# Input normalisation and transposes moved into the opening of the memory attention, with changed orders at chunk borders

**Profile.** How to read it: one execution, slowest core, us unless ns; L and a number is a source line. 1 busy time by engine, 2 the same in 40 slices (tenths; PEclk the granted TensorE clock), 3 DMA queues, 4 the chain that set the end, 5 groups by cost and what they waited for, 6 DMA issues and landing times. The chain is left out here.

```text
span 1763.4 us, 40246 instructions
## 1 busy us (share of the span) xinstructions
PE 1572.6 (89%) x14992; PEld 1178.8 (67%) x14992; DVE 1021.2 (58%) x2188; ACT 1069.2 (61%) x2624; POOL 519.3 (29%) x945
## 2 busy tenths in 40 slices
PE   2899999999999999998399995699899999989886
PEld 2788888888888888887378784343333333438775
DVE  5555566556555566555245534767778888624442
ACT  2766677667766777766244432156767778874332
POOL 2232333333333333232353220132222411134222
PEclk9999999999999999999699996568989999999998
DMA  6100001000100000000502144402120000000000
GB/s 227 46 5 4 1 14 41 5 3 10 43 5 4 4 10 5 5 3 5 173 1 79 66 152 164 151 2 61 50 61 2 2 2 1 2 10 1 13 13 24
DMA packets 47900, 64.86 MB, mean 37 GB/s; under 512 B 6240, under 2 KB 29568, under 8 KB 47232
## 3 DMA queue, kind: packets, MB, share of 16 engines
q1 hardware_dynamic: 39648, 51.20, 8.7%
q10 hardware_dynamic: 8096, 11.54, 2.1%
HBM read 41.47 MB, written 20.99 MB: 35 GB/s over the span
## 5 line engine op out<-in xcount | busy, mean ns | idle before, releaser
L2020 ACT ACTIVATE att_probs<-att_keyed_ps 128x512 f32<-128x512 f32 (+3 forms) x640 | 306.5, 532 | 139.3 <-PE att_keyed_ps L1921 124.3
L2029 DVE TENSOR_REDUCE att_maxima<-att_rows_ps 128x2 f32<-128x1024 f32 (+3 forms) x320 | 334.5, 1063 | 86.0 <-PE att_rows_ps L1906 45.9
L1940 PE MATMUL att_out_ps<-att_probs,values_v_ones 128*32 128x256 f32 (+1 forms) x2304 | 186.0, 396 | 3.5 <-ACT att_out_t L2003 3.1
L534 POOL TENSOR_TENSOR mem_v_rest<-mem_v,mem_beta_rest 128x512 f32<-128x512 f32 x64 | 82.0, 1282 | 303.4 <-DVE mem_probs L917 286.1
L559 POOL TENSOR_TENSOR mem_weighted_memory<-mem_from_memory,mem_beta 128x512 f32<-128x512 f32 x64 | 81.6, 1275 | 235.6 <-ACT mem_from_memory L776 235.6
L900 DVE TENSOR_TENSOR mem_memory<-mem_memory,mem_rows_ps 128x258 f32<-128x258 f32 x120 | 45.4, 420 | 144.5 <-PE mem_rows_ps L653 144.5
L828 ACT ACTIVATE mem_probs_t<-mem_turn_ps 128x256 f32<-128x256 f32 x64 | 24.4, 382 | 156.9 <-PE mem_turn_ps L722 156.9
L1940 PEld LDWEIGHTS att_out_ps<-att_probs,values_v_ones 128*32 128x32 f32 x2304 | 47.0, 111 | 77.7 <-ACT att_probs L2020 47.8
L896 DVE TENSOR_TENSOR mem_memory<-mem_memory,mem_rows_ps 128x516 f32<-128x516 f32 x64 | 44.3, 692 | 92.5 <-PE mem_rows_ps L653 92.5
L653 PE MATMUL mem_rows_ps<-mem_neg_delta,mem_sigma_k 64*128 64x129 f32 x1024 | 91.6, 297 | 3.0 <-DVE mem_att L924 1.9
L816 ACT ACTIVATE mem_probs<-mem_probs,mem_neg_max 128x64 f32<-128x64 f32 x256 | 86.0, 337 | 2.1
(11 more groups left out here) (329 smaller groups left out, 4665.9 us busy)
## 6 DMA issues: line engine op xcount, KB each, us to landing
q_parts<-front_parts SPq DMA_DIRECT2D x24, 256.0 KB
stacks_k_rest<-k_parts SPq DMA_DIRECT2D x24, 256.0 KB, 9.5
k_parts<-front_parts SPq DMA_DIRECT2D x18, 256.0 KB
stacks_q_odd<-q_parts ACTq DMA_DIRECT2D x16, 256.0 KB, 4.7
in_x<-L_attn_x SPq DMA_DIRECT2D x4, 512.0 KB, 5.6
raw_k<-L_attn_Wk SPq DMA_DIRECT2D x4, 512.0 KB, 4.5
raw_q<-L_attn_Wq SPq DMA_DIRECT2D x4, 512.0 KB, 5.3
raw_v<-L_attn_Wv SPq DMA_DIRECT2D x4, 512.0 KB, 6.3
```

Source lines behind the costliest of these rows:

```text
L534: pool.tensor_tensor(v_rest[b][:, p], v[b][:, p], beta_rest[:], ALU.mult).then_inc(v_rest_ready.sem, 1)
L1940: last = pe.matmul(out_ps[2 * HD * i:2 * HD * (i + 1), low:high], v_ones.weights(kb, side * PAIRS1 + 2 * g + hp), probs[:, s % 3, hp, side ...
L2020: act.activation(probs[:, s % 3, i // SIDES, i % SIDES, off:CHUNK], keyed_ps[:, (G * s + i) % 3, off:CHUNK], ACT.Exp, scale=HD ** -0.5).th ...
L2029: dve.reduce_max(maxima[:, :, hp, r, kc], rows_ps[:, place_of["rows", 2 * t + hp] % 2, :, 0:width], AX_X).then_inc(rows_read, 1)
```

**Starting point.**

| | us |
|---|---|
| median of 3 runs | 1773.41 (1770.62 to 1774.63) |
| the profiled execution: its time | 1765.06 |
| its span in the trace | 1763.4 |
| TensorE busy | 1572.6 (89% of the span) |
| VectorE busy | 1021.2 (58%) |
| ScalarE busy | 1069.2 (61%) |
| GpSimd busy | 519.3 (29%) |

**Task.**

```python
def step(carry, seg):            # 16 heads of 128, one segment of 64 tokens
    mem, z = carry
    sigma_q = elu(qq) + 1.0
    att_dot = softmax(where(causal, qq @ kk.T / sqrt(128), -inf)) @ vv
    att_mem = sigma_q @ mem / (sigma_q @ z)
    sigma_k = elu(kk) + 1.0
    delta = vv - sigma_k @ mem / (sigma_k @ z)
    mem_new = mem + sigma_k.T @ delta
    z_new = z + sigma_k.sum(-2)
    att = beta * att_mem + (1.0 - beta) * att_dot
    return (mem_new, z_new), att.reshape(SEG, H * DV) @ Wo
...
x = x + layernorm(memory_attention(layernorm(x)))
x = x + layernorm(ffn0(layernorm(x)))      # (silu(x@Wg) * (x@Wu)) @ Wd, 1024 hidden
x = x + layernorm(attention1(layernorm(x)))
x = x + layernorm(ffn1(layernorm(x)))      # the same form, integer weights with scales
```

**Change tried.** The input norm is no longer a stage of its own. Its loads, statistics, transposes and splits stand in the opening of the memory attention: chunk 0 goes ahead of the first units, chunks 1 to 3 between them. GpSimd computes the reciprocal deviation (as a power) where ScalarE computed a square root; the transposes go to the psum tile rows_ps. The output weights are loaded and split in four pieces, and their low parts are computed by GpSimd in the first four pairs. Within the memory attention, the pairs of the middle of a group are written out instead of looped; the probabilities are transposed into a half of a psum tile that they share with y alone, sigma_k has two buffers and its transposes stand ahead of the odd update, y is copied earlier, and the odd update of the memory is done by head couples. In the front stage the k and v projections of a chunk move from the end of the next chunk to j = 2 of the one after; post norm and merge of a chunk's output stand together at j = 1, in the back stage too, where the transposes and projection of the attention's output also move ahead.

```diff
-        self.turned = m.ps(name + "_turned", [P, KD, CHUNK])
...
+        sigma_k = [m.sb(f"sigma_k{b}", [P, 2, COUPLES, DH]) for b in range(2)]
...
+        probs_turn_ps = y_ps.rearrange("p (i c) -> p i c", c=P)
...
+        norm, turn = Norm(m, core, "norm"), Turn(m, core, rows_ps)
...
+        updated, memory_ready = Beat(m, "updated", 2), Beat(m, "memory_ready", 1 + COUPLES)
...
-        raw_o = [sigma[b][:].rearrange("p x i t s c -> p (x i t s c)").rearrange("p (j n) -> p j n", n=D) for b in range(2)]
+        raw_o = [v_rest[1][:].rearrange("p h s i d -> p (h s i d)")] + [r[:].rearrange("p k n -> p (k n)") for r in raw]
+        raw_o = [r.rearrange("p (j n) -> p j n", n=D) for r in raw_o]
...
-                with eng.Fori(1, QUADS - 1) as i:
+                for i in range(1, QUADS - 1):
...
             sp.sem_inc(w_loaded.sem, w_loaded.per)
+            load_x(0)
             sp.dma_start(beta_heads[:, 0, :], betas.rearrange("a h b d -> (a h) (b d)")).then_inc(betas_loaded, 16)
+            load_first(0)
+            load_first(1)
+            load_x(1)
+            load_first(2)
+            load_x(2)
+            load_x(3)
...
+            for i in range(3):
+                w_lo.wait(sp, 0, i + 1)
+                load_o(i + 1)
+            sp.wait_ge(ones_ready, 1)
+            fill_spare_rows(sp, ones, q_parts, k_parts, spare_filled)
+            sp.wait_ge(o_lo_ready, O_PIECES)
...
+            norm.pool(pool, 0)
             for h in range(2):
-                for part in range(2):
-                    key_order(h, h, h, part)
-
+                pool.wait_ge(turn.hi_ready, KD)
+                key_order(h, h, h, 0)
+                pool.wait_ge(turn.lo_ready, KD)
+                key_order(h, h, h, 1)
+                norm.pool(pool, h + 1)
             beta_rest_loaded.wait(pool, 0)
-            for p in range(2):
-                weigh_values(0, 0, p)
+            weigh_values(0, 0, 0)
+            norm.pool(pool, CHUNKS - 1)
+            weigh_values(0, 0, 1)
+            pool.wait_ge(turn.lo_ready, KD * CHUNKS)
...
+                if x.n < O_PIECES:
+                    split_o(x.n)
...
             def turn_sigma(n, h, b, p):
 
-                if p == 0:
-                    sigma_ready.wait(pe, h)
-                probs_t_ready.wait_before(pe, n)
+                sigma_ready.wait(pe, h, 2 * p + 1)
+                att_lo_ready.wait_before(pe, n, 2)
...
             def retrieve(x, seg):
                 if seg == EVEN:
-                    memory_ready.wait_before(pe, x.n)
                     from_memory_ready.wait_before(pe, x.n)
                 else:
                     memory_ready.wait(pe, x.n, 1)
                 for i in range(COUPLES):
+                    if seg == EVEN:
+                        memory_ready.wait_before(pe, x.n, COUPLES - i)
...
+            pe.wait_ge(ident_ready, 1)
+            turn.pe_turn(pe, 0)
+            pe.wait_ge(turn.lo_ready, KD)
+            first_unit(0)
+            first_unit(1)
+            turn.pe_turn(pe, 1)
+            for u in (2, 3, 4):
+                first_unit(u)
+            turn.pe_turn(pe, 2)
             score(0, 0, 0, 0)
+            first_unit(5)
             turn_sigma(0, 0, 0, 0)
+            turn.pe_turn(pe, 3)
             pe.wait_ge(memory_reset, 1)
+            pe.wait_ge(turn.lo_ready, KD * CHUNKS)
...
                 probs_ready.wait(pe, x.n)
-                att_lo_ready.wait_before(pe, x.n)
+                if x.slot == 0 and not x.first:
+                    y_copied.wait(pe, x.q - 1)
                 for i in range(COUPLES):
-                    mm = pe.transpose(turn_ps[:, i, :], probs[:, i, :, :].rearrange("p b c -> p (b c)"), core.ident[:])
+                    mm = pe.transpose(probs_turn_ps[:, i, :], probs[:, i, :, :].rearrange("p b c -> p (b c)"), core.ident[:])
                 mm.then_inc(probs_turned.sem, 1)
-                update(x.n, ODD)
                 if x.has_next_pair:
                     turn_sigma(x.n + 1, x.next_h, x.next_b, 1 - x.p)
-                    score(x.n + 1, x.next_h, x.next_b, 1 - x.p, x.q - 1 if x.slot == 0 and not x.first else None)
+                update(x.n, ODD, x.slot)
+                if x.has_next_pair:
+                    score(x.n + 1, x.next_h, x.next_b, 1 - x.p)
...
-            act.wait_ge(o_loaded, 32)
-            for i in range(2):
-                act.activation(o_hi[:, i * (HEADS // 2):(i + 1) * (HEADS // 2), :], raw_o[i], ACT.Copy).then_inc(o_hi_ready, 1)
-            for u in range(UNITS):
+            split_first(0)
+            split_first(1)
+            turn.act_hi(act, 0, 0)
+            split_first(2)
+            unit(0, 0, 0)
+            unit(0, 0, 1)
+            turn.act_hi(act, 1, 1)
+            for u in (2, 3, 4):
                 unit(0, 0, u)
+            turn.act_hi(act, 2, 2)
+            unit(0, 0, 5)
+            turn.act_hi(act, 3, 3)
...
                 if x.slot == 0 and not x.first:
                     copy_y(x.q - 1)
+                if x.n < O_PIECES:
+                    split_o(x.n)
+                probs_turned.wait(act, x.n)
+                act.activation(probs_t[:].rearrange("p i b c -> p (i b c)"), y_ps, ACT.Copy).then_inc(probs_t_ready.sem, 1)
...
-                    for half in range(2):
-                        a = HOME[seg][half]
-                        last = dve.tensor_tensor(memory[:, a], memory[:, a], update_ps[:, half], ALU.subtract)
-                    last.then_inc(memory_ready.sem, 1)
+                    for i in range(COUPLES):
+                        dve.tensor_tensor(memory[:, :, i], memory[:, :, i], update_ps[:, 1::-1, i],
+                                          ALU.subtract).then_inc(memory_ready.sem, 1)
...
+            def normalise_x(c):
+                dve.wait_ge(norm.rstd_ready, c + 1)
+                reach(dve, turn.turned_ready, KD * c)
+                for r in range(R):
+                    last = dve.tensor_scalar(turn.xn[:, r, :], x_tile(c)(r), norm.mean_var[:, r, 0:1], norm.rstd[:, r:r + 1],
+                                             ALU.subtract, ALU.mult)
+                last.then_inc(turn.xn_ready, 1)
...
+            statistics(0)
+            normalise_x(0)
+            split_weights(0, 0)
+            turn.dve_lo(dve, 0, 0)
+            split_weights(0, 1)
+            statistics(1)
+            split_weights(0, 2)
+            normalise_x(1)
+            unit(0, 0, 0)
+            make_betas()
+            unit(0, 0, 1)
+            turn.dve_lo(dve, 1, 1)
+            statistics(2)
+            unit(0, 0, 3)
+            normalise_x(2)
+            unit(0, 0, 4)
+            statistics(3)
+            turn.dve_lo(dve, 2, 2)
             dve.wait_ge(mask_loaded, 16)
-            for u in range(UNITS):
-                unit(0, 0, u)
             score_max(0)
+            normalise_x(3)
+            turn.dve_lo(dve, 3, 3)
...
-            turns += [("ffn", n, FB - 1)] + ([("k", n - 1, 0), ("v", n - 1, 0)] if n else [])
-        turns += [(kind, CHUNKS - 1, 0) for kind in "qkv"]
+            turns += [("ffn", n, j) for j in range(LAG + 1)] + ([("k", n - 2, 0), ("v", n - 2, 0)] if n > 1 else [])
+            turns += [("ffn", n, j) for j in range(LAG + 1, FB - 1)] + ([("q", n - 1, 0)] if n else [])
+            turns += [("ffn", n, FB - 1)]
+        turns += [(kind, CHUNKS - 2, 0) for kind in "kv"] + [(kind, CHUNKS - 1, 0) for kind in "qkv"]
         ffn = Ffn(m, weights, xt, turns)
         turned = Turned(m, core)
...
+                    if j == LAG and n > 1:
+                        project(n - 2, "k")
                     if j >= LAG:
                         ffn.down(pe, n, j - LAG)
                     elif n > 0:
                         ffn.down(pe, n - 1, FB + j - LAG)
+                    if j == LAG and n > 1:
+                        project(n - 2, "v")
...
-                if n > 0:
-                    project(n - 1, "k")
-                    project(n - 1, "v")
             for j in range(FB - LAG, FB):
                 ffn.down(pe, CHUNKS - 1, j)
+            for kind in "kv":
+                project(CHUNKS - 2, kind)
             turn("next", CHUNKS - 1)
...
-                        if j == 1:
+                        if j == LAG - 1:
                             out_1(n - 1)
-                        if j == 2:
                             out_2(n - 1)
+                        if j == LAG:
+                            if n > 1:
+                                split(n - 2, "k")
+                            next_1(n - 1)
+                            if n > 1:
+                                values(n - 2)
...
                     pe.wait_ge(turned.lo_ready, KD * (use("in", n) + 1))
                 for j in range(FB):
                     ffn.gate_up(pe, n, j)
+                    if j == O_AFTER and n + 1 < CHUNKS:
+                        project(n + 1)
                     if j >= LAG:
                         ffn.down(pe, n, j - LAG)
                     elif n > 0:
```

(129 more changed lines are left out.)

52 lines of the change are left out of this document (26 added, 26 removed).

**Effect.** Run time went down by 4.3%.

| | before | after |
|---|---|---|
| median, us | 1773.20 (1770.62 to 1774.63, 4 runs) | 1697.14 (1690.01 to 1705.28, 4 runs) |
| ratio, 95% interval | | 0.9574 (0.9529 to 0.9619) |
| the profiled execution: its time / its span | 1765.06 / 1763.4 | 1697.58 / 1695.9 |

The kernel is faster by 76 us by the medians and by 67.5 us between the two traces. (The traced execution of before was 8 us quicker than its median; the traced one of after stood at its median.)

What follows compares the result with a forecast made beforehand. TensorE, busy for 89% of the span, was taken to bound most of the kernel. Savings of 19 + 10 + 12 + 3 = 44 us off 1773.4 gave about 1729 us, range 1710 to 1752; faster with 0.94.

Steps and rivals of the forecast that it cites:

- The seams between chunks: Front and back stages: two thirds of the down projection's merge waits go, 12 us, plus 3 us at the stage's end.
- The memory attention: Scores' 8.9 us wait for the copy of y gone, 1 us more for reordered transposes and removed loops: 10 us off.
- the copy of y: Memory attention: TensorE's 8.9 us wait before the scores goes with the earlier copy.
- the loops: Memory attention: removing them, together with the reordered transposes, saves 1 us.
- Instruction supply (the way to the other side): Written-out pairs stall TensorE 2 us at each of 24 former loop passes, opening gives nothing: 1796 us; slower had 0.03.
- The opening: Kernel's start: interleaved, it lasts VectorE's work plus the first chunk's 9.1 us latency, some 41 us instead of 60: 19 off.

**Why the prediction was wrong: right places, prices too low.**

The kernel went from 1773.2 to 1697.1 us, ratio 0.9574 (0.9529 to 0.9619), where 1729 us and at the lowest 1710 us were forecast. The direction and the stages that gain were right, the prices were not. The main cause of the outcome: TensorE, the bounding engine, lost its idle stretches in four places, 23.4 us in the opening, 16.7 in the memory attention, 15.2 in the front stage and 16.8 in the back stage, and in the front and back stages the idle time had cost more than its length. Put back alone, the old back stage and the old front stage cost 17 and 13 us, and so did the old order of the opening with 14 us.

- **The seams between chunks (forecast 15 us for front and back, measured 32.0): the step that failed.** The forecast took two thirds of the down projection's waits for the merge of the chunk before (9.1 and 9.6 us) and 3 us at the front stage's end. Three things were missing. First, three quarters of the merge's wait went, not two thirds: 18.7 us fell to 4.8. Second, I left out waits that the reordering touches as well: in the back stage the gate matmuls' wait for the projection's reader (4.5 us) and a wait for the transposed attention output (1.7 us), and at the front stage's end 5.8 us of wait went instead of 3. Third, the clock: behind each of the back stage's three waits of 3.2 us the granted clock fell, and matmuls that start 0.12 us apart at 2.4 GHz started 0.21 us apart at 1.2 GHz. TensorE's busy time for the same matmuls fell by 4.7 us in the front and 4.3 us in the back stage. Together: 23.0 us less of waits and 9.0 us less of busy time make up the 32.0. Runs showed the waits and the clock alike. With the old back stage put back alone the stage took 184.3 us against 167.7; with the old front stage put back alone 215.7 against 200.4. With the old kernel's waits filled by 72 matmuls that nobody needs, the clock of the stage's middle rose from 0.96 to 1.00 and the stage got 3.6 us shorter, although the merge came no earlier. The Trainium skill, "TensorE: Matmul & The Clock Gate", section "What's actually happening", has the same two levels, 1.2 GHz for an idle engine and 2.4 GHz for a busy one; the trace agrees, 0.21 us from one matmul to the next behind the wait and 0.12 us later.
- **Which of the moves did it.** With the merge alone moved to j = 1 the back stage took 177.9 us, so this gave 6.4 us of the 16.6; the other 10.2 us came with the attention output's transposes, projection and statistics moved ahead, which gives TensorE work during the rest of the wait and ends the two smaller waits. The forecast had credited the merge alone. In the front stage the moves were only put back together, so their shares aren't shown.
- **The memory attention (forecast 10 us, measured 16.7): right on the copy of y, wrong on the loops.** The copy's wait of 8.9 us went, as forecast (0.54 us in each of 15 pairs, 8.1 us). The removed loops and the reordered transposes were put at 1 us together, without a reason; the profile showed 2.1 us of "issue" waits on the read of the memory, and 1.5 us of these went with the loops. With the loops of the old kernel written out and nothing else changed, the memory attention got 9.5 us shorter. The price stood in the pairs' periods, which I hadn't compared: 10.6 to 11.4 us in a loop, 10.55 us outside. Both together make 17.6 us; the difference to 16.7 stands at the changes of group, where nine pairs take 1.3 us longer in the changed kernel, and at the end, where one takes 0.4 us less. The new order of transposes and updates within a pair gave nothing measurable elsewhere: the old order reaches 10.55 us too. What it is in a looped body that costs the time was not shown.
- **Instruction supply (the way to the other side): it didn't happen.** The worst case was straight code that stalls TensorE for 2 us at each of 24 former loop passes. There were 8 passes, so the same price would have made 16 us and not 48, and the kernel no slower than before even with an opening that gave nothing. And it didn't stall: straight code was the faster form, and the longest wait for issue in the changed memory attention is 1.6 us, at its first read. The Trainium skill, "Runtime: NRT & Kernel Launch", section "Instruction fetch mechanics", names taken branches, not long straight code, as what stalls the fetch. The trace agrees on the sign, 9.5 us less without loops; the loss didn't show as one stall at the branch but as up to 0.9 us in many pairs, so that branches were its cause is not shown.
- **The opening (forecast 19 us, measured 23.4): right in mechanism, a little low.** The forecast was VectorE's work plus the first chunk's latency, about 41 us; the first read of the memory came at 39.2 us instead of 62.6. With the new stage but the old order (four chunks first, then the units) it came at 53.9 us, so 14.7 us are the interleaving. The forecast used a length of 60 us where 62.6 was right, and counted VectorE's full 31.8 us, part of which (4.5 us for the output weights' low parts) moved to GpSimd; VectorE's busy time in the new opening is 27.9 us.
- **The rest of the gap.** Between the traces 67.5 us went; the medians differ by 76. The second attention, whose code is the same in all these kernels, took 481 to 503 us, with granted clocks of 0.90 to 0.85, so a single execution can be several us off either way.

**What to carry to other kernels.**

Price an idle stretch of TensorE by its length plus the stretch at the lower granted clock, where one follows it: look at how far apart the matmuls start after the wait, not only at the row of waits. When work is moved at a seam, list all waits of that stage, since an earlier producer and a filler for the remaining gap act together. Compare the period of a looped body with that of the same body outside the loop before calling a loop free; here 1.5 us of a price of 9.5 stood in the table of waits as issue, and 6.8 us as busy time.

**What the runs showed of the hardware that I had not expected.**

- Adding 72 matmuls to idle stretches made a stage 3.6 us shorter (184.5 to 180.9 us), with the granted clock of its middle at 1.00 instead of 0.96.
- After 3.19 us idle the matmuls, but for the first, still started 0.12 us apart for 1.4 us, then 0.21 us apart for 3.3 us, then 0.12 again; the slow stretch lies behind the wait, where the row of the wait doesn't point. Waits of 1.4 and 1.5 us in the same places left the granted clock at 1.00.
- The length of a wait alone didn't decide. Behind the last merge wait of the back stage, 2.4 us, the granted clock fell to 0.72 over 6 us in the changed kernel and with the merge alone moved, and stayed at 1.00 in two kernels whose back stage is the changed one. Behind the three waits of 3.0 us in the front stage of the kernel before it fell twice; the 6 us behind each:

```profile
925.10:931.10 6.00, 5.92 (x37) 5.42 (x38) 2.81 (x13) 1.23 (x2) 2.26 (x2) 1.00 0.01 3
973.30:979.30 6.00, 5.96 (x25) 5.08 (x26) 2.02 (x10) 0.63 (x1) 2.24 (x2) 0.72 0.02 6
1023.00:1029.00 6.00, 5.95 (x20) 5.27 (x21) 2.02 (x10) 0.63 (x1) 2.22 (x2) 0.50 1.05 389
```

- A loop over pairs, on all engines, cost 9.5 us in 32 of the 64 pairs, about 0.3 us for each, with hardly any of it shown as a wait: 6.8 us stood as busy time of TensorE, for the same matmuls at the same granted clock.
